# Fewer gathers ahead of the loop, more of them inside it, in a graph attention kernel

**Trace summary.** The page is one execution under the profiler, slowest core; times in us unless marked ns, Lnnn a source line. Parts: engine busy times, 40 slices in busy tenths (PEclk is TensorE's granted clock), DMA queues, the critical chain, the costliest instruction groups (busy, mean ns, idle before and its releaser), DMA issues.

```text
span 714.1 us, 12565 instructions
## 1 busy us (share of the span) xinstructions
PE 597.5 (84%) x3162; PEld 531.0 (74%) x3162; DVE 602.1 (84%) x2592; ACT 517.1 (72%) x1166; POOL 447.3 (63%) x444
## 2 busy tenths in 40 slices
PE   2699339105989899899999999999999999999993
PEld 2599239104879798787987887888888888899993
DVE  1598259205999999999999999999999999999983
ACT  3552014104789698788988997998898889899997
POOL 3157367778768787677886887788787772122112
PEclk9999999756999999999999999999999999999998
DMA  9976746222678687676887787777777786567565
GB/s 269 345 255 218 153 137 191 64 64 83 192 216 242 191 250 235 181 220 194 262 255 218 221 242 220 235 236 239 221 240 220 225 249 204 182 202 212 178 197 168
DMA packets 137268, 148.64 MB, mean 208 GB/s; under 512 B 13929, under 2 KB 125696, under 8 KB 137195
## 3 DMA queue, kind: packets, MB, share of 16 engines
q1 hardware_dynamic: 117070, 119.09, 53.1%
q0 software_dynamic: 15536, 26.45, 13.8%
q10 hardware_dynamic: 4588, 2.28, 1.2%
HBM read 111.51 MB, written 56.41 MB: 235 GB/s over the span
## 4 chain that ended last, share of the span: by engine, by line
DVE 36%; PE 30%; POOL 15%; issue 10%; DMA 5%; ACT 2%; ACTq 0%; POOLq 0%; SPq 0%; DVEq 0%
PE R L1032 16%; POOL G L717 12%; PE A L1022 8%; DVE X L1394 8%; DVE junk L1127 7%; DVE stats L1400 7%; DVE M L1352 6%; PE R L945 3%; POOL rstd L749 2%; DMA ds_table<-in_src 2%; ACT X L881 1%; DMA c_lin<-c_out 1%; PE pC L938 1%; PE A L938 1%; DMA rows_i<-in_dst,row_i 1%
## 5 line engine op out<-in xcount | busy, mean ns | idle before, releaser
L1032 PE MATMUL R<-WT,AT 128*128 128x256 f32 x1564 | 410.1, 389 | 45.7 <-ACT AT L865 44.5
L717 POOL DMA_INDIRECT G<-in_x,srcidx x313 | 331.9, 1060 | 104.2 <-issue 84.2
L1032 PEld LDWEIGHTS R<-WT,AT 128*128 128x128 f32 x1564 | 275.9, 192 | 86.9 <-ACT AT L865 60.3
L881 ACT ACTIVATE X<-X,nmr,rstd 128x256 f32<-128x256 f32 x391 | 228.0, 587 | 39.7 <-DVE nmr L1429 39.4
L874 ACT ACTIVATE R<-bn_all,has_col 128x256 f32<-128x256 f32 x391 | 186.9, 478 | 62.1 <-DVE X L1394 57.6
L1022 PE MATMUL A<-M,G 128*128 128x160 f32 x1252 | 224.0, 302 | 0.7 <-DVE M L1352 0.7
L1022 PEld LDWEIGHTS A<-M,G 128*128 128x128 f32 x1252 | 206.6, 193 | 17.0 <-DVE M L1352 0.8
L1394 DVE SCALAR_TENSOR_TENSOR X<-R,X 128x256 f32<-128x256 f32 x391 | 160.2, 410 | 10.3 <-PE R L1032 10.1
L1400 DVE BATCH_NORM_STATS2 stats<-X 128x6 f32<-128x256 f32 x391 | 161.3, 413 | 0.0
L865 ACT COPY AT<-A 128x320 f32<-128x320 f32 x313 | 128.5, 411 | 24.5 <-PE A L1022 18.9
L1127 DVE CUSTOM_DVE_ANT_0 junk<-G,u_bc 128x256 bf16<-128x256 f32 x313 | 127.7, 412 | 0.9 <-DMA G<-in_x,srcidx 0.9
(11 more groups left out here) (147 smaller groups left out, 313.1 us busy)
## 6 DMA issues: line engine op xcount, KB each, us to landing
X<-in_x SPq DMA_DIRECT2D x97, 512.0 KB, 5.3
out<-X SPq DMA_DIRECT2D x97, 512.0 KB, 3.5
X<-in_edge_attr SPq DMA_DIRECT2D x21, 320.0 KB, 7.1
ea_own<-in_edge_attr SPq DMA_DIRECT2D x18, 320.0 KB, 5.9
G<-in_x,srcidx POOLq DMA_INDIRECT x313, 3.4
ds_table<-in_dst ACTq DMA_DIRECT2D x1, 1552.0 KB
ds_table<-in_src SPq DMA_DIRECT2D x1, 1552.0 KB
c_table<-c_lin SPq DMA_DIRECT2D x1, 1296.0 KB
```

Source lines behind the costliest of these rows:

```text
L717: pool.indirect_dma_start(G[:, g % RG, :], None, x, bass.IndirectOffsetOnAxis(ap=srcidx[:, g:g + 1], axis=0), bounds_check=N - 1, oob_is_e ...
L881: act.activation(tile, tile, ACT.Identity, bias=nmr[:, t:t + 1], scale=rstd[:, t:t + 1])\
L1032: mm = pe.matmul(projected(t), AT[:, c, at:at + P], WT[:, c, :], start=False, stop=(c == KC - 1), skip_group_check=True)
```

**Timings so far.**

| | before |
|---|---|
| time, median of 3 runs | 716.74 us (716.57 to 717.06) |
| profiled execution: its time, and its span | 715.88 us, 714.1 us |
| busy: PE, DVE, ACT, POOL | 597.5 (84%), 602.1 (84%), 517.1 (72%), 447.3 (63%) us |
| chain of waits, by engine | DVE 36%, PE 30%, POOL 15%, issue 10%, DMA 5% |
| POOL gathers (L717), 313 of them | 331.9 us busy, 1060 ns mean |
| DVE idle ahead of `nmr` (L1429), for POOL's `rstd` | 44.6 us in 13 waits |
| from 128 to 168 us: busy PE, DVE, ACT, POOL | 3.24, 0.61, 0.48, 31.00 us |
| from 168 to 250 us: busy PE, DVE, ACT, POOL | 74.23, 81.22, 66.48, 61.88 us |
| from 410 to 500 us: busy PE, DVE, ACT, POOL | 87.63, 89.01, 78.45, 71.39 us |

**Reference program.**

```python
h = x @ Wn.T + bn
e = edge_attr @ We.T + be
xj = h[src]; ee = e
a = leaky_relu(sum((xj + ee) * attn, axis=-1), 0.01)
m = segment_max(a, dst, N)
a = exp(a - m[dst])
denom = segment_sum(a, dst, N)
a = a / (denom[dst] + 1e-16)
out = relu(segment_sum(xj * a[..., None], dst, N))
return layernorm(x + out)            # eps 1e-5, over the 256 features
```

**Modification.** POOL makes 40 gathers ahead of the loop in place of 72. In the loop it then makes one gather a step for the first 12 steps and nine in ten steps after that, until this meets the old limit, `need(t) + 72`, which grows by eight in ten steps. The fallback path (`Else`), which this input does not take, waits for the smaller number of gathers.

```diff
-CWIN_AT, CW_AT = 30, 38
+CWIN_AT, CW_AT, GATHERED_BEFORE = 30, 38, 40
...
 def gathered_to(t):
 
-    return min(NS, max(need(t), 0) + RG)
+    if t < 0:
+        return GATHERED_BEFORE
+    early = min(t + 1, VAR + 4)
+    return min(NS, max(need(t), 0) + RG, GATHERED_BEFORE + early + 9 * (t + 1 - early) // 10)
...
-            for g in range(RG):
+            for g in range(GATHERED_BEFORE):
                 if g == CWIN_AT:
...
                 for t in range(LAST_STEP):
-                    for g in range(gathered_to(t - 1) if t else RG, gathered_to(t)):
+                    for g in range(gathered_to(t - 1), gathered_to(t)):
                         gather(g)
...
                 for i in range(RG // 4):
-                    pool.wait_ge(s_gather[i], 16 * 4)
+                    if 4 * i < GATHERED_BEFORE:
+                        pool.wait_ge(s_gather[i], 16 * 4)
```

**Outcome.** Run time went down by 3.0%.

The changed kernel takes 695.62 us (693.69 to 697.28, 4 runs) against 716.9 us (716.57 to 718.26) before: a ratio of 0.9699, 95% interval 0.967 to 0.9727, or 21.3 us less. The profiled execution took 695.42 us with a span of 693.7 us, 20.4 us less than before.

What follows compares the result with a forecast made beforehand. The prediction took POOL to become the bound of loop steps 14 to 301. Removing the 39.7 us wait, less 1 us remaining and 11 us given back, takes 28 us off 716.7: 689 us, range 681 to 696 us.

Steps and rivals of the forecast that it cites:

- The wait at the first root goes: At the loop's start, VectorE's 39.69 us wait for `rstd` shrinks to about 1 us, with the value there at about 129.2 us.
- The gathers come back inside the loop and POOL becomes its bound: Loop steps 14 to 301: 260 gathers instead of 231, so POOL needs 425 us against 419 us and bounds the stage.
- 11 us given back: Loop steps 14 to 301: stage estimated at 430 us, 11 us of the gain lost as small VectorE waits for `rstd`.
- The way to the other side: POOL-bound loop: a gather costs 1.47 us, not 1.33, adding 36 us; kernel ends near 725 us; slower had chance 0.02.
- After step 302 nothing changes: Rest of the loop, after step 301 in the prediction: no further gain or loss.

**Why the prediction was right or wrong.**

The time (695.6 us) lies at the upper edge of the forecast (689 us, 681 to 696 us), inside it by 0.4 us, while the slowest single run took 697.28 us; that it fell inside is in part luck. The direction and the mechanism held; the sum missed by 7 us, in the term for what the loop gives back.

**The wait at the first root goes: right.** Before, VectorE stood still for 39.7 us at loop step 14, because POOL had to make all gathers up to number 81 before the first root. The prediction named 72 gathers there; 72 stand ahead of the loop and 10 more in its first steps, so the change takes 30 gathers off this path. It expected about 1 us of the wait to remain; none did, but VectorE came there 1.5 us later, and the kernel was 38.25 us ahead at this point. That the early root alone is not the gain was shown by a kernel that made the 30 gathers right behind it: the wait came back one root later, 36.96 us long, and the kernel took 714.06 us.

**The gathers come back inside the loop and POOL becomes its bound: right.** This is the main cause of the measured outcome: 38.25 us won at the first root, less 17.8 us given back between steps 14 and 302, where POOL now makes 30 more gathers, leaves 20.5 us. With a memset in the place of those 30 gathers the kernel took 682.34 us and gave back 2.6 us; with a power in their place, a tenth of a microsecond longer than a gather's turn, and their rows not moved either, it took 695.74 us and gave back 18.7 us. So POOL's time is the main cost; the transfer can have a share of up to some 3 us, which is what the longer power may hide. VectorE waits where a stretch between two roots holds eight gathers and VectorE is quick: POOL needs 12.6 to 13.4 us for five such stretches, and VectorE had done these eight steps in 10.2 to 10.8 us.

**The term that was too small: "11 us given back".** It was 17.8 us. The prediction held the stage at 430 us (425 us of POOL's work and some 4 us of idle time that it cannot use); from root to root it took 436.7 us.

On VectorE's side the waits for `rstd`, the only kind that the prediction had in this term, grew by 11.4 us, about as it said. It put at nothing what makes up the rest: 3.2 us of waits for gathered rows, 1.0 us more of waits for TensorE's projection, and 2.2 us that stand in no named wait. On POOL's side the 7 us are two parts:

- POOL's work was 428 us. The prediction took a gather's turn as busy time plus the gaps marked "issue", 1.33 us. It counted all 9.1 us of gaps marked as ended by TensorE as real waits. They are 30 gaps: 20 of 0.3 us and nine of 0.19 us, as they stand ahead of any gather behind another gather or behind a root, and a single longer one of 1.35 us. So only about 1 us was a real wait. In the changed kernel a turn was 1.347 us, and 260 turns are 350 us, not 346 us. The roots were 36 and not 37, which took back 1.5 us.
- POOL's unusable idle time was 8.6 us, not 4 us. Of it 3.9 us stand in one stretch, behind VectorE's wait of 2.6 us for gathered rows to land; the other 4.7 us are near the estimate. The prediction had looked at `rstd` alone and not at the lead of the gathers over the scores: the last gather that this score needs started 3.7 us before VectorE was ready for it, with a root between it and the gathers ahead. With the 30 gathers replaced by memsets a landing wait of 2.0 us was still there, in the same stretch, so it comes mainly from the order and not from POOL's load. With 54 gathers ahead of the loop it is gone.

The Trainium skill, in "Perfetto Trace Analysis", section "DMA Instruction — SWDGE (GPSIMD)", says that the interval shown for a DMA issued by GpSimd ends when the last descriptor is written and not when the data has moved. The trace agrees: POOL shows 1.06 us for a gather, and its rows land 3.7 us after issue in the median and 6.2 us at most.

**The way to the other side**, a gather that gets dearer beside a denser VectorE, did not come: the mean was 1057 ns in the stage, against 1068 ns before, and a turn was 1.35 us, not 1.47 us.

**After step 302 nothing changes: right.** The kernel is 20.49 us ahead there and 20.46 us at the end.

One thing stays open: about 0.8 us ahead of step 102 is lost in the changed kernel, and also, by 0.9 us, in the kernel that made the 30 gathers right behind the first root and had the old schedule from there on. In both VectorE waits 0.6 to 0.7 us there for TensorE's projection, which it does not in the kernel before or with 54 gathers ahead of the loop. No run here tells why TensorE comes later.

**What to carry to other kernels.**

When an in-order engine both fetches ahead and computes something that others wait for, its work must be placed by the idle time of each stage: work taken off the front is only won as far as the later stage has time to spare. Here the first 16 moved gathers cost 4.5 us of the 22.7 us that they won and the next 14 cost 13.2 us of 15.5 us. Compare the engine's whole turn, gaps included, with the time of the steps between two handovers, stretch by stretch (12.7 us against 10.2 us), since a rule that gives one stretch an extra item makes the others wait there even where the averages match. And a busy share says little: POOL showed 64% over the span and was the bound of the loop with 8.6 us of waiting in 437 us.

**What the runs showed of the hardware.**

- A gather on POOL shows a gap of 0.30 us behind another gather, and of 0.19 us behind a root, besides its own 0.99 us at least and 1.06 us in the mean. The trace of the kernel before names TensorE as the releaser of 30 such gaps, and only one of them is longer (1.35 us).
- POOL's power on 128 x 6 values took 1.37 us in the median and 1.45 us on average, where 6/8 of the time for 128 x 8 (1.67 us) would be 1.25 us.
- TensorE stood nearly idle in the long wait of the kernel before (3.24 of 40 us busy), and its granted clock averaged 0.57 of 2.4 GHz in those 40 us; in the 82 us behind them it averaged 0.94.
